# Key and first query of the first group projected together, chunk by chunk of the tokens

## What was changed

The load of the first query head's weights is issued ahead of the four token chunks, and ScalarE and VectorE split them ahead of the tokens too. TensorE no longer projects the key through all four chunks and then the first query: for each chunk of the tokens it does the three matmuls of the key and then the three of the query, into two banks. Both banks are signalled at the end. All other work and its order stay.

```diff
@@ sync engine
             load_half("kv0", 0)
+            load_q0(0)
             for c in range(HC):
                 load_x(c)
-            load_q0(0)
@@ tensor engine, l0_step
-                    project(k_bank(n)[:, :], f"kv{n}", P, 0, all_tokens, x_chunk if n == 0 else None) \
+                    project(k_bank(n)[:, :], f"kv{n}", P, 0, all_tokens) \
                         .then_inc(s_kv0 if n < 2 else s_a[0], 1)
+                def first_k_and_q():
+
+                    weight_half_ready("kv0", 0)
+                    for c in range(HC):
+                        x_chunk(c)
+                        k_last = project(k_bank(0)[:, :], "kv0", P, 0, all_tokens, chunks=(c,))
+                        if c == 0:
+                            pe.wait_ge(s_q0, 1)
+                        q_last = project(A[q_at(0, 0)[0]][:, :], "q0", P, 0, all_tokens, chunks=(c,))
+                        if c == HC - 1:
+                            k_last.then_inc(s_kv0, 1)
+                            q_last.then_inc(s_a[q_at(0, 0)[0]], 1)
+
                 def q(n, h):
-                    if n == h == 0:
-                        pe.wait_ge(s_q0, 1)
-                    else:
-                        weight_half_ready(f"q{n}", h // 2)
+                    weight_half_ready(f"q{n}", h // 2)
...
                 if not back:
-                    k(0)
-                    q(0, 0)
+                    first_k_and_q()
                     q(0, 1)
                     scores(0)
                     q(0, 2)
@@ scalar engine
             first_weights_high("kv0", 0)
+            first_queries_high(0)
             for c in range(HC):
                 x_high(c)
-            first_queries_high(0)
@@ vector engine
             first_weights_low("kv0", 0)
+            first_queries_low(0)
             for c in range(HC):
                 x_low(c)
-            first_queries_low(0)
             dve.wait_ge(s_rope, 16 * N_ROPE)
```

## The program it belongs to

```python
q = (x @ wq).reshape(B, S, 32, 128)
k = (x @ wk).reshape(B, S, 8, 128)
v = (x @ wv).reshape(B, S, 8, 128)
q, k = _rope(q, pos), _rope(k, pos)
scores = jnp.einsum('bqhgd,bshd->bhgqs', q.reshape(B, S, 8, 4, 128), k) * sm_scale
scores = jnp.where(allowed, scores, neg)          # causal, window of 128
out = jnp.einsum('bhgqs,bshd->bqhgd', softmax(scores), v).reshape(B, S, 4096)
x = layernorm(x + out @ wo)
# then ffn, a second attention and a second ffn, each with its residual and layernorm
```

## The kernel as it stood

| what | value |
|---|---|
| time, median of 3 runs | 527.33 us (527.03 to 527.7) |
| profiled execution: its own time | 527.16 us |
| its span, slowest of 8 cores (core 6) | 525.2 us (cores: 521.6 to 525.2) |
| mean granted TensorE clock, die 0 / die 1 | 0.987 / 0.984 |
| busy: PE / DVE / ACT / POOL | 95% / 80% / 57% / 64% of the span |
| PE's share of the chain that ended last | 83% |
| PE busy from 0 to 8, 8 to 15, 15 to 20, 20 to 25, 25 to 31 us | 8.00, 4.07, 5.00, 3.05, 5.43 us |
| granted clock in the same stretches | 1.00, 0.90, 0.50, 0.96, 0.72 |
| PE busy from 31 to 50, 50 to 60, 60 to 75 us | 19.00, 7.13, 15.00 us |
| granted clock in the same stretches | 1.00, 0.90, 0.84 |

### Its profile

How to read it: one execution, slowest core, us unless ns; L and a number is a source line. 1 busy time by engine, 2 the same in 40 slices (tenths; PEclk the granted TensorE clock), 3 DMA queues, 4 the chain that set the end, 5 groups by cost and what they waited for, 6 DMA issues and landing times.

```text
span 525.2 us, 9632 instructions; the slowest of 8 cores (521.6 to 525.2 us)
## 1 busy us (share of the span) xinstructions
PE 498.6 (95%) x3304; PEld 427.2 (81%) x3304; DVE 421.0 (80%) x879; ACT 297.9 (57%) x803; POOL 334.0 (64%) x490
## 2 busy tenths in 40 slices
PE   8699799999999999999999999899999998999893
PEld 7588688888888988988888888789988976776672
DVE  2669879989988988988987987869978559898576
ACT  3467566756756766756657656621311458888310
POOL 0666989999898994973952961998667758011000
PEclk9789799999999999999999999999999999999998
DMA  7247032322313221221220220223131322000001
GB/s 147 108 116 223 21 115 86 102 82 63 98 61 102 81 76 45 83 84 37 80 81 2 80 82 0 81 82 101 56 118 50 101 70 93 2 2 2 1 1 40
DMA packets 13008, 37.46 MB, mean 71 GB/s; under 512 B 1824, under 2 KB 2080, under 8 KB 12832
## 3 DMA queue, kind: packets, MB, share of 16 engines
q1 hardware_dynamic: 12960, 36.85, 22.7%
HBM read 36.32 MB, written 0.52 MB: 70 GB/s over the span
## 4 chain that ended last, share of the span: by engine, by line
PE 83%; DVE 9%; ACT 3%; DMA 2%; issue 2%; SPq 0%; DVEq 0%; ACTq 0%
PE bank L522 23%; PE bank L523 22%; PE bank L524 22%; PE bank L891 4%; PE bank L877 3%; PE bank L676 2%; DMA stage<-in_w_q 2%; PE bank L917 2%; ACT probs L1126 1%; DVE newton L1616 1%; ACT work L1080 1%; DVE stats L1591 1%; ACT probs L1260 1%; DVE xn L1628 1%; PE bank L684 1%
## 5 line engine op out<-in xcount | busy, mean ns | idle before, releaser
L428 POOL CAST wq_h<-stage 128x256 fp32r<-128x256 f32 x92 | 52.2, 568 | 60.0 <-PE bank L524 48.4
L430 POOL TENSOR_TENSOR wo_l<-stage,wo_h 128x256 fp32r<-128x256 f32 x96 | 82.0, 854 | 7.7
L430 POOL TENSOR_TENSOR wq_l<-stage,wq_h 128x256 fp32r<-128x256 f32 x92 | 75.9, 825 | 7.4
L522 PE MATMUL bank<-xT_h,wq_h 128*128 128x512 f32 (+1 forms) x200 | 74.8, 374 | 3.3 <-DVE wq_l L1402 2.9
L1080 ACT ACTIVATE work<-bank 64x512 f32<-64x512 f32 (+3 forms) x105 | 60.8, 579 | 28.6 <-PE bank L524 19.4
L523 PE MATMUL bank<-xT_l,wq_h 128*128 128x512 f32 (+1 forms) x200 | 72.9, 365 | 0.0
L524 PE MATMUL bank<-xT_h,wq_l 128*128 128x512 f32 (+1 forms) x200 | 72.8, 364 | 0.0
L428 POOL CAST wo_h<-stage 128x256 fp32r<-128x256 f32 x96 | 60.4, 629 | 10.3 <-PE bank L524 6.9
L522 PE MATMUL bank<-wo_h,aT_h 128*128 128x512 f32 x152 | 60.8, 400 | 3.2 <-ACT probs L1126 1.8
L523 PE MATMUL bank<-wo_l,aT_h 128*128 128x512 f32 x152 | 59.4, 391 | 0.0
L524 PE MATMUL bank<-wo_h,aT_l 128*128 128x512 f32 x152 | 59.4, 391 | 0.0
(11 more groups left out here) (165 smaller groups left out, 1435.9 us busy)
## 6 DMA issues: line engine op xcount, KB each, us to landing
stage<-in_w_o SPq DMA_DIRECT2D x16, 512.0 KB, 3.7
stage<-in_w_q SPq DMA_DIRECT2D x14, 512.0 KB, 3.7
stage<-in_w_kv SPq DMA_DIRECT2D x16, 256.0 KB, 2.5
stage<-in_w_down SPq DMA_DIRECT2D x4, 512.0 KB, 3.7
probs<-in_xT SPq DMA_DIRECT2D x4, 256.0 KB, 6.1
stage<-in_w_q SPq DMA_DIRECT2D x4, 256.0 KB, 9.3
xn<-in_x SPq DMA_DIRECT2D x1, 1024.0 KB, 9.3
stage<-in_w_up0a SPq DMA_DIRECT2D x2, 512.0 KB, 3.5
```

Source lines behind the costliest of these rows:

```text
L428: nc.gpsimd.tensor_copy(w_h[key][:, piece], raw).then_inc(s_high, 1)
L430: last = nc.gpsimd.tensor_tensor(w_l[key][:, piece], raw, word(w_h[key][:, piece]), ALU.subtract)
L522: nc.tensor.matmul(out_ap, ah, bh, start=first, stop=False, skip_group_check=skip)
```

## Expected

The prediction took the third query's projection to be bound by GpSimd's last split at 26.59 us. It summed 0.5 us left there and 0.5 us estimated for clock and other engines: 527.3 - 1.0 = 526.3 us, range 524.4 to 527.6 us.

## On the chip

Run time went up by 0.75%.

The changed kernel takes 531.6 us against 527.33 us, medians of 9 runs each. The ratio, which leaves out the disturbed executions (one of the kernel before, at 571 us, and two of the changed kernel, at 590 and 595 us), is 1.0075 with a 95% interval of 1.0042 to 1.0107: it is slower. Measured once more, beside the experiments, it was 1.0061 (1.0038 to 1.0084).

What follows compares the result with a forecast made beforehand.

Steps and rivals of the forecast that it cites:

- within 0.2%: Whole kernel: the case that the time stays within 0.2% of the kernel before, chance 0.47 (faster 0.46, slower 0.07).
- With the weights first, key and query should both be done by about 13 us.: Start-up on TensorE: key and first query projections both end by about 13 us; first query's projection formerly ran from 14.63 us.
- The key is rotated no earlier: Key's rotation: stays at 15.37 us, when the rotary tables are used; the query's three passes of 0.69 us follow at once.
- 5.4 us of waits: TensorE's early waits, 2.88 us for weights and 2.53 us for the rotated query: most becomes a wait before the third projection.
- GpSimd's last split at 26.59 us: Before the third query's projection: this split, ending at 25.86 + 0.73 = 26.59 us, is needed first and does not move.
- The 0.5 us between that split and the projection: Third query's projection: started at 27.08 us, split ends at 26.59 us, so 0.5 us is left to gain.
- The 0.5 us for a shorter stretch at the half clock: TensorE from 27.37 us, plus VectorE and ScalarE finishing the first head earlier: an estimated further gain of 0.5 us.
- The way to the slower side: First query's rotation slows GpSimd's value-half splits and fourth head's weight load, plus longer half clock: 528.5 us; slower, chance 0.07.

## Review

### Why the prediction was wrong

The forecast was 526.3 us, about 1 us faster, with "within 0.2%" as likely; the kernel took 531.6 us and is 0.75% slower.

**The main cause.** Key and first query were projected in turns, so the key's bank was full only with the 21st of 24 matmuls instead of the 12th, and TensorE had next to nothing left to run while the other engines worked on the key. ScalarE's and VectorE's next jobs after the key's swap (ScalarE's copy of the bank with its halves exchanged, 1.2 us) and rotation (three passes, 2.3 us on core 6) were the high and the low part of the second query's weights, the one thing that TensorE wanted next. TensorE stood still for 4.1 us for them on the mean of the cores (1.0 us before), then ran most of that projection at the half clock on every core (the 1.2 GHz level, granted 0.50 on core 6, with matmuls 0.43 us apart instead of 0.23; 4.2 us from the first to the last start in the mean instead of 2.7). The second query's rotation came late with it, TensorE waited another 2.0 us for that in the mean (none before), and the second scores slid from 30.2 to 31.5 us in the mean and from 31.4 to 34.6 us on core 6. Two edits to this chain each take the loss back: with the joint projection undone and the new load order kept the ratio was 1.0005 (0.9983 to 1.0027), and with the joint projection kept and the second query's weights split ahead of the key's swap and rotation it was 1.0009 (0.9987 to 1.0031), against 1.0061 (1.0038 to 1.0084) for the changed kernel measured beside them.

**"With the weights first, key and query should both be done by about 13 us."** This step failed first, and the others rested on it. It gave the weights their earlier landing and let the tokens land as before. The 256 KB of weights went ahead of the tokens: on core 6 the first chunk reached ScalarE at 9.14 us instead of 6.80, the last high part ended at 13.62 us instead of 10.01, and the joint projection ended at 18.2 us. Late tokens alone were not the loss, though: with weights first and separate projections they were as late, the key's bank was full at 15.0 us in the mean (11.7 before, 15.7 in the changed kernel) and the time was that of before, and with the tokens first and the joint projection the time was worst, ratio 1.0106 (1.0068 to 1.0145).

**"The key is rotated no earlier", 15.37 us, and the query's rotation follows at once.** It was taken as the same start; it was 3.5 us later, 18.88 us on core 6, since the key's bank and not the rotary tables came last. And the query's rotation does not follow at once: the split of the second query's weights stands between the two on VectorE. The sum never asked what stands behind the key in that queue, and so it put the wait for the second query's weights at nothing, where 4.1 us were measured. It counted on 5.4 us of waits turning into one new wait; on core 6 those 5.4 us did go, and 3.3 us for the first token chunk, 4.15 us for the second query's weights and 2.3 us ahead of the second scores came. The Trainium skill, "TensorE: Matmul & The Clock Gate", section "Architectural detail: the array is 16× 32×32, not 1× 128×128", states that ScalarE and VectorE are strictly first in, first out. By that rule the trace agrees: the low part began at 21.33 us, right behind the rotation, although its weights had landed before 18.80 us, when ScalarE took them up without waiting.

**The third query's projection needs GpSimd's last split at 26.59 us, "and nothing in that chain of loads and splits is moved".** In the changed kernel that floor carried on no core. GpSimd finished earlier, at 25.33 us on core 6 and 23.9 us in the mean instead of 25.4. It took up the value half 0.4 us sooner on core 6, and its first four passes there took 2.3 us instead of 3.1, at a time when VectorE was less busy; what each was worth, and whether VectorE was the reason for the second, was not tested. The projection waited for TensorE itself and started at 29.34 us on core 6. The 0.5 us between that split and the projection was also no measure of what could be gained: in the kernel before six of the eight cores already waited 1.2 to 3.2 us for the split, and only core 6 and core 0 had 0.5 us.

**The 0.5 us for a shorter stretch at the half clock.** It did not come. TensorE's pause became one long one ahead of the second query's projection, and the half clock moved from the third query's projection to the second's, on which the second scores now waited. The length of the stretches times what the clock was short, from 7 to 45 us, stayed at 3.4 us in the mean of the cores in one profiled execution of the changed kernel and was 4.9 us in another; on core 6 it rose from 5.1 to 6.8 us in the first. With 16 matmuls whose results nothing uses put into that pause the ratio was 1.0000 (0.9984 to 1.0016), so keeping the clock up pays back the loss although the second query's weights come no earlier. How much of the loss is clock and how much is idle time stays open: such matmuls in the waits of the kernel before also took 1.5 us off the mean span of its 8 cores (ratio 0.9991, 0.9964 to 1.0018), against 3.4 us in the changed kernel.

**The way to the slower side** that was named, GpSimd slowed by VectorE with 528.5 us, did not happen. The real one was visible in the code: the joint loop puts the key's signal behind three chunks of another projection, and the split of the second query's weights stands right behind the key's swap and rotation on two engines.

**The spread.** In the second measurement of the changed kernel the mean span of the 8 cores grew by 2.6 us against the kernel before (522.9 to 525.5 us) and that of the slowest core by 2.9 us (525.4 to 528.3 us), so most of the loss is common to all cores. In its first profile the cores that began the key's swap last, 0, 5 and 6 at 17.6 to 18.1 us, had spans of 526.8, 528.5 and 528.8 us; those that began it first, 4 and 7 at 13.2 to 13.4 us, had 523.2 and 520.1 us. The metric takes the slowest core, so it pays for a late start on any one. The other profile of the same kernel shows this less: there the spans lie within 4.2 us.

### What to carry to other kernels

Before two accumulations are interleaved, ask who waits for the first one alone: interleaving makes the first result nearly as late as the second, leaves TensorE no work to cover what the other engines do with it, and moves back all that is queued behind it on engines that take their work in order, even work that has its inputs already. When a load is put ahead of others, move the others back by its landing in the same sum. And once one projection of a start-up chain is late, look at what the next one needs and in whose queue it stands, before looking for the floor set further on.

### What the runs showed that was not expected

- Matmuls whose results nothing uses, in a wait of 4 us, made the kernel 0.6% faster than without them (ratios to before 1.0000 and 1.0061), since the projection behind the wait then ran at 0.23 instead of 0.43 us a matmul. Put where a core happens not to wait, they delay the next projection by their full length: 1.4 us for six on one core.
- The eight cores run one program, yet the first token chunk was taken up between 6.7 and 9.9 us in the changed kernel (5.7 to 7.1 us before). With it the key's swap spread over 4.9 us (3.0 before) and, in that execution, the spans over 8.7 us (3.6 before); in the other profile of the changed kernel the first chunk was taken up between 5.5 and 10.0 us and the spans lay within 4.2 us.
